# Routing ahead of the shared blocks, and a second mixture whose weights are the stationary operand

## What was changed

In layer 0, the second half's transposes, logits and counts go ahead of the shared up blocks 1 and 2; the key transposes go between the pieces of the first half's `shared_down`; the key split moves from GpSimd to VectorE; the sum with the second half's shared block goes behind the first two norms of the queries. In the second mixture the rows are split into fp16 halves once per token before they are scattered; a block of 128 by 128 gate or up weights is the stationary operand (24 matmuls of 128 columns instead of 6 of 512 and one bias matmul), so that the activations come out with channels on the partitions and go to the down matmul without a transpose; the gate and up biases are added by VectorE from a table per tile; the weight split also sets the gate and up columns apart. The diff, cut to its core:

```diff
@@ -325,12 +333,12 @@
             for e in range(E):
                 sp.dma_start(w2_sb[:, e, 0:HC - 1, :], W2[e, 0:(HC - 1) * P, :].rearrange("(c p) d -> p c d", p=P)).then_inc(w2_in, 16)
             sp.dma_start(w2_sb[0:HR, :, HC - 1, :], W2[:, (HC - 1) * P:H, :].rearrange("e p d -> p e d")).then_inc(w2_in, 16)
-            GB = E * GU // P
-            sp.dma_start(bias_in[:, 0:GB], gate_up_b.rearrange("e j -> (e j)").rearrange("(p c) -> p c", p=P)).then_inc(bias_in_s, 16)
-            sp.dma_start(bias_in[:, GB:], down_b.rearrange("e j -> (e j)").rearrange("(p c) -> p c", p=P)).then_inc(bias_in_s, 16)
+            sp.dma_start(bias_in[:, :], down_b.rearrange("e j -> (e j)").rearrange("(p c) -> p c", p=P)).then_inc(bias_in_s, 16)
             for n in range(E):
                 sp.dma_start(disp1[n * T:(n + 1) * T, :].rearrange("(p r) d -> p (r d)", p=P).rearrange("p (a c) -> p a c", c=2 * RW), empty).then_inc(zero1_out, 16)
 
+            for e in range(E):
+                sp.dma_start(gub[:, e, :, :], gate_up_b[e].rearrange("(m p c) -> p m c", p=P, c=2), allow_slow_non_contiguous=True).then_inc(gub_in, 16)
             sp.wait_ge(disp0_in, 16 * NT)
             for c in range(4):
...
@@ -489,9 +504,7 @@
                         in_=xn[:, i, :], in_offset=None, bounds_check=E * CAP - 1, oob_is_err=False,
                     ).then_inc(disp0_in, 16)
 
-            scatter0(0)
-
-            pool.wait_ge(bias_in_s, 32)
+            pool.wait_ge(bias_in_s, 16)
             src = bias_in[:, :]
             for k in range(3):
                 link(g.tensor_copy(bias_p[:, k, :], src))
@@ -499,15 +512,8 @@
                     link(g.tensor_tensor(bias_r[:, k, :], src, bias_p[:, k, :], ALU.subtract))
                     src = bias_r[:, k, :]
             g.memset(v17[:, :, :, HD:HD + 1], 1.0).then_inc(bias_p_ok, 1)
+            scatter0(0)
             scatter0(1)
-
-            pool.wait_ge(x1_ok, 2)
-            link(g.memset(splk[:, :, :, 3, :], 0.0))
-            g.memset(splk[:, :, :, 3, 0:1], MAX_UNIT).then_inc(aux_ok, 1)
-            for t in range(NT):
-                c = ctx_sb[:, t, :].rearrange("p (h c) -> p h c", h=HEADS)
-                pool.wait_ge(k_hi, t + 1)
-                g.tensor_tensor(splk[:, t, :, 1, :], c, splk[:, t, :, 0, :], ALU.subtract).then_inc(k_lo, 1)
             for p in range(NP2):
                 pool.wait_ge(ctx_in_s[p], 16)
             g.tensor_copy(v17[:, :, :, 0:HD].rearrange("p i h c -> p (i h) c"),
...
@@ -655,15 +661,26 @@
                     act.wait_ge(sh_ok, n - 1)
                 a.activation(thb[:, n % 2, :], ps[:, up_bank(p, m), :], ACT.Tanh, scale=0.5).then_inc(sh_th, 1)
 
+            def k_evac(t):
+                b, j = divmod(t, TPB)
+                act.wait_ge(k_ps, t + 1)
+                a.activation(ktb[:, b, :, j * P:(j + 1) * P], ps16(6), ACT.Copy).then_inc(ktb_act, 1)
+
             x1_evac(0)
+            for t in range(3):
+                k_high(t)
             sh_tanh(0, 0)
             ex0(0)
+            for t in range(3, 5):
+                k_high(t)
+            x1_evac(1)
+            for t in range(5, NT):
+                k_high(t)
+            ex0(1)
             sh_tanh(0, 1)
-            x1_evac(1)
-            ex0(1)
             sh_tanh(0, 2)
-            for t in range(NT):
-                k_high(t)
+            for t in range(0, NT, 2):
+                k_evac(t)
 
             def xd_evac(e):
                 act.wait_ge(xdT_ps, e + 1)
...
@@ -684,7 +701,9 @@
                 act.wait_ge(w_in[w_load[e][0]], 32 * w_load[e][1])
                 if e >= 6:
                     act.wait_ge(w_lo, e - 2)
-                a.activation(split_at(e, 0, 0, WE), stage[e], ACT.Copy, scale=WS).then_inc(w_hi, 1)
+                for dst, src in zip(parts_of(split_at(e, 0, 0, WE), True), parts_of(stage[e], False)):
+                    last = a.activation(dst, src, ACT.Copy, scale=WS)
+                last.then_inc(w_hi, 1)
 
             xd_evac(0)
             xd_evac(1)
...
@@ -748,14 +762,17 @@
             def x_evac(b):
                 misc_evac(("x", b), xrT[:, :, :], ps[:, 7, :].rearrange("p (k t) -> p k t", k=KC))
 
-            def second_copy(b):
-
+            def row_high(b):
                 act.wait_ge(xn_ok, 3 * NT + 2 * b + 2)
                 act.wait_ge(ids_ok, 1)
-                a.activation(xn2[:, 2 * b:2 * b + 2, 0:D], xn[:, 2 * b:2 * b + 2, 0:D], ACT.Copy).then_inc(xn2_ok, 1)
-
-            for t in range(0, NT, 2):
-                k_evac(t)
+                a.activation(halves(xn2, b)[:, 0], xn[:, 2 * b:2 * b + 2, 0:D], ACT.Copy, scale=XS).then_inc(row_hi, 1)
+
+            def second_copy(b):
+
+                act.wait_ge(row_lo, b + 1)
+                act.wait_ge(misc_ps, USE[("x", b)] + 1)
+                a.activation(xn[:, 2 * b:2 * b + 2, 0:D], xn2[:, 2 * b:2 * b + 2, 0:D], ACT.Copy).then_inc(xn2_ok, 1)
...
                 act.wait_ge(gh_ok, t + 1)
-                a.activation(th1[:, t % 2, :], gh[:, t % 2, :], ACT.Tanh, scale=1.702).then_inc(th1_ok, 1)
+                a.activation(th1[:, t % 2], gh[:, t % 2], ACT.Tanh, scale=1.702 * 0.5 / GS).then_inc(th1_ok, 1)
 
             def act_high(t):
                 act.wait_ge(act_ok, t + 1)
                 if t >= 2:
-                    act.wait_ge(aT_ps, t - 1)
+                    act.wait_ge(oe1_ps, t - 1)
                     act.wait_ge(act_lo, t - 1)
-                a.activation(asp[:, t % 2, 0], actv[:, t % 2, :], ACT.Copy).then_inc(act_hi, 1)
-
-            def at_evac(t):
-                if t >= 2:
-                    act.wait_ge(oe1_ps, t - 1)
-                evac(actT[:, t % 2].rearrange("p l k t -> p (l k t)"), ps[:, 4 + t % 2, 0:I].bitcast(FP16), aT_ps, t + 1, aT_ok)
+                a.activation(asp[:, t % 2, 0], actv[:, t % 2], ACT.Copy).then_inc(act_hi, 1)
 
             def mk_evac(t):
                 if t >= 4:
                     act.wait_ge(made1_in[t % 4], 16 * (t // 4))
                 act.wait_ge(oe1_ps, t + 1)
-                a.activation(mk1[:, t % 4, :], ps[:, 6 + t % 2, 0:D], ACT.Copy, scale=1.0 / (WS * WS)).then_inc(mk1_ok, 1)
+                a.activation(mk1[:, t % 4, :], ps[:, 6 + t % 2, 0:D], ACT.Copy, scale=1.0 / OS).then_inc(mk1_ok, 1)
 
             for t in range(3):
                 xt_evac(t)
             tile_tanh(0)
             for t in range(NTILE1 + 2):
+                if t < NTILE1:
+                    act_high(t)
                 if t + 3 < NTILE1:
                     xt_evac(t + 3)
-                if t < NTILE1:
...
@@ -1011,14 +1025,31 @@
             divide(1, 1)
             dve.wait_ge(x1_ok, 2)
             stats(3, 1, 4, 4)
+            def k_evac(t):
+                b, j = divmod(t, TPB)
+                dve.wait_ge(k_ps, t + 1)
+                v.tensor_copy(ktb[:, b, :, j * P:(j + 1) * P], ps16(7)).then_inc(ktb_dve, 1)
+
+            def k_low(tiles):
+                for t in tiles:
+                    c = ctx_sb[:, t, :].rearrange("p (h c) -> p h c", h=HEADS)
+                    dve.wait_ge(k_hi, t + 1)
+                    v.tensor_tensor(splk[:, t, :, 1, :], c, splk[:, t, :, 0, :], ALU.subtract).then_inc(k_lo, 1)
+
+            normal(3, 1, 4, 4)
             route0(0)
-            normal(3, 1, 4, 4)
+            link(v.memset(splk[:, :, :, 3, :], 0.0))
+            v.memset(splk[:, :, :, 3, 0:1], MAX_UNIT).then_inc(aux_ok, 1)
             slots0(0)
+            k_low(range(0, 2))
+            route0(1)
             swiglu_shared(0, 0)
-            route0(1)
             slots0(1)
+            k_low(range(2, NT))
             swiglu_shared(0, 1)
             swiglu_shared(0, 2)
+            for t in range(1, NT, 2):
+                k_evac(t)
             v.memset(bias3[:, :], 0.0).then_inc(zeros_ok, 1)
             residual(0, 2, 4, sho_ps, 1, xs_ok)
 
...
@@ -1047,10 +1075,9 @@
                 swiglu_shared(1, m)
                 if m < 2:
                     split_low(m)
-            for t in range(1, NT, 2):
-                k_evac(t)
-            residual(1, 2, 4, sho_ps, 2, xs_ok)
-            dve.wait_ge(xs_ok, 2)
+            dve.wait_ge(sh_ok, HC * NP2)
+            dve.wait_ge(zero_out, 16 * 2)
+            dve.wait_ge(zero1_out, 16 * E)
             for n in range(4):
                 v.memset(splq[n][:, :, 3, :], 0.0).then_inc(zeros_ok, 1)
...
@@ -1106,6 +1133,11 @@
                                          ixf[:, sl, k:k + 1].to_broadcast([P, 2, E]), ALU.is_equal))
                 v.tensor_tensor(ohb[:, sl, :], oh[:, 0, sl, :], oh[:, 1, sl, :], ALU.add).then_inc(oh1_ok, 1)
 
+            def row_low(b):
+                dve.wait_ge(row_hi, b + 1)
+                v.scalar_tensor_tensor(halves(xn2, b)[:, 1], xn[:, 2 * b:2 * b + 2, 0:D], XS, halves(xn2, b)[:, 0],
+                                       ALU.mult, ALU.subtract).then_inc(row_lo, 1)
+
             def slots1(b):
                 sl = slice(2 * b, 2 * b + 2)
...
@@ -1135,14 +1167,16 @@
             combine0(1)
```

(217 more changed lines are left out.)

71 lines of the change are left out of this document (31 added, 40 removed).

## What the kernel has to compute

```python
# layer 0, mixture: top 1 of 8, H = 352, plus a shared expert
probs = softmax(xt @ Wg); eidx = argmax(probs)
pos = (cumsum(oh) * oh).sum(-1) - 1; keep = pos < C
h = silu(xd @ W1) * (xd @ W3); oe = h @ W2
out = take(oe, flat) * (gate * keep)
shared = (silu(xt @ sw1) * (xt @ sw3)) @ sw2
x = x + tanh(g_ffn[0]) * (out + shared)
# layer 1, attention: 16 heads, causal, keys and values from the context
x = x + tanh(g_xattn[1]) * mha(layernorm(x), ctx, ctx)
# layer 1, mixture: top 2 of 8, I = 256
logits = h @ router_weight.T + router_bias
gate_up = einsum('th,ehj->etj', h, gate_up_proj) + gate_up_proj_bias
gate = minimum(gate_up[..., ::2], 7); up = clip(gate_up[..., 1::2], -7, 7)
act = (up + 1) * gate * sigmoid(1.702 * gate)
expert_out = einsum('eti,eih->eth', act, down_proj) + down_proj_bias
x = x + tanh(g_ffn[1]) * einsum('te,eth->th', scores, expert_out)
```

## The kernel as it stood

| | before |
|---|---|
| time, median of 3 runs | 348.82 us |
| profiled execution: time | 348.68 us |
| profiled execution: span of its instructions | 346.9 us |
| mean granted TensorE clock, share of full speed | 0.868 |
| TensorE matmuls busy | 250.1 us (72%) |
| VectorE busy | 219.7 us (63%) |
| ScalarE busy | 137.0 us (40%) |
| GpSimd busy | 107.3 us (31%) |
| chain that ended last: TensorE, VectorE, DMA | 56%, 24%, 6% |

### Profiler output for the unedited kernel

One profiled execution on the slowest core, in us unless ns is written; L12 is line 12 of the kernel. 1 busy time (PEld: TensorE's weight loads), 2 busy tenths in 40 slices (PEclk: granted clock), 3 DMA queues, 4 the chain that ended last, 5 costly groups with the idle time before them and its releaser, 6 DMA issues.

```text
span 346.9 us, 5978 instructions
## 1 busy us (share of the span) xinstructions
PE 250.1 (72%) x1948; PEld 169.7 (49%) x1956; DVE 219.7 (63%) x550; ACT 137.0 (40%) x257; POOL 107.3 (31%) x163
## 2 busy tenths in 40 slices
PE   1799289948999988078787778773308999999710
PEld 1579264547999547044233344351204666666500
DVE  7899975272322181999778784635654777777416
ACT  1552412141222242225747536623203677666500
POOL 6100111568122200353000105043430466566620
PEclk9999859869999999759999998966557999999865
DMA  6999999915060159000020101010124133310137
GB/s 179 305 392 393 305 359 380 339 62 129 15 206 33 37 160 325 2 2 1 16 80 0 68 26 49 17 61 17 63 66 122 60 88 100 89 53 39 38 115 248
DMA packets 36589, 43.70 MB, mean 126 GB/s; under 512 B 7371, under 2 KB 28406, under 8 KB 36560
## 3 DMA queue, kind: packets, MB, share of 16 engines
q1 hardware_dynamic: 30864, 37.18, 32.8%
q0 software_dynamic: 2640, 6.12, 4.8%
q10 hardware_dynamic: 3056, 0.02, 0.5%
HBM read 25.44 MB, written 18.94 MB: 128 GB/s over the span
## 4 chain that ended last, share of the span: by engine, by line
PE 56%; DVE 24%; DMA 6%; issue 6%; ACT 4%; POOL 2%; SPq 1%; DVEq 0%; POOLq 0%; ACTq 0%
PE ps L1248 43%; DVE arena L1071 4%; PE ps L1466 4%; PE ps L1470 3%; DVE st L865 2%; DVE xn L875 2%; PE ps L1660 2%; PE ps L1633 1%; DVE arena L912 1%; DMA x_sb<-in_x 1%; DVE arena L913 1%; DMA arena<-made 1%; DMA disp<-wts,sidx 1%; DMA ctx_sb<-arena 1%; DVE x_sb L945 1%
## 5 line engine op out<-in xcount | busy, mean ns | idle before, releaser
L1248 PE MATMUL ps<-wts,arena 128*128 (+1 forms) x324 | 66.7, 344 | 1.8 <-issue 0.8
L1248 PEld LDWEIGHTS ps<-wts,arena 128*128 128x128 f16 (+1 forms) x324 | 36.2, 114 | 18.0 <-issue 1.3
L598 ACT ACTIVATE arena<-ps 128x256 f16<-128x256 f32 (+2 forms) x58 | 29.2, 506 | 34.1 <-PE ps L1633 19.0
L469 POOL TENSOR_SCALAR rs<-mv 128x2 f32<-128x2 f32 (+1 forms) x12 | 3.0, 248 | 122.4 <-DVE mv L868 122.2
L1071 DVE TENSOR_REDUCE arena<-ps 128x4 f32<-128x1024 f32 (+1 forms) x24 | 28.9, 1220 | 8.4 <-PE ps L1470 8.4
L570 POOL DMA_INDIRECT made<-arena x23 | 22.8, 991 | 23.0 <-ACT arena L828 22.4
L737 ACT ACTIVATE arena<-ps 128x1024 f32<-128x1024 f32 x24 | 24.3, 1021 | 13.9 <-PE ps L1470 13.5
L1248 PE MATMUL ps<-xT,sw_sb 128*128 128x512 f32 x48 | 24.9, 676 | 0.0
L1248 PE MATMUL ps<-arena,wts 128*128 128x128 f32 x192 | 22.8, 276 | 1.0 <-DVE x_sb L945 1.0
L1248 PEld LDWEIGHTS ps<-arena,wts 128*128 128x128 f32 x192 | 22.1, 192 | 1.3 <-issue 1.2
L565 POOL TENSOR_TENSOR arena<-arena 128x256 f16<-128x256 f32 x23 | 15.8, 685 | 15.8 <-ACT arena L817 15.4
(11 more groups left out here) (218 smaller groups left out, 536.5 us busy)
## 6 DMA issues: line engine op xcount, KB each, us to landing
disp<-zrow SPq DMA_DIRECT2D x9, 1040.0 KB, 13.4
wts<-in_L_ffn_W SPq DMA_DIRECT2D x16, 352.0 KB, 7.4
wts<-in_L_ffn_gate_up_proj SPq DMA_DIRECT2D x8, 512.0 KB, 4.7
arena<-made SPq DMA_DIRECT2D x12, 256.0 KB, 3.7
arena<-disp SPq DMA_DIRECT2D x23, 130.0 KB, 2.1
wts<-in_L_ffn_W SPq DMA_DIRECT2D x8, 256.0 KB, 6.9
wts<-in_L_ffn_down_proj SPq DMA_DIRECT2D x8, 256.0 KB, 5.9
xn<-disp SPq DMA_DIRECT2D x4, 260.0 KB, 3.7
```

What stands on the lines that cost most here:

```text
L598: a.activation(dst, src, ACT.Copy).then_inc(done, 1)
L1248: return t_.matmul(o, lhsT=l, rhs=r, start=start, stop=stop)
```

## On the chip

Slower: a run takes 5.2% more time than it did.

The change makes the kernel slower: 366.03 us (median of 4 runs, 365.11 to 368.53) against 348.56 us for the kernel before in the same comparison (347.69 to 348.94), a ratio of 1.0516 with a 95% interval of 1.046 to 1.0572. Each ratio in this document compares those runs of either kernel that lie within 1.5% of its fastest.

A forecast was written before the change was run, and what follows sets the result against it. TensorE was taken to bound the second mixture, with VectorE becoming a second limit. 348.8 - 9.3 (tiles and end) - 7 (way to the attention) + 1.5 (splits) = 334 us; predicted 335 us, range 326 to 345.

The forecast's parts named there:

- so I count 1.3 to 1.5 us for the 24 and a TensorE period near 2.25 us: Second mixture: 24 gate and up matmuls per tile at the key transposes' rate, weight loads hidden; present period 2.72 us.
- The way in which it could end slower: Second mixture: 24 matmuls at 0.10 us instead of 0.055, period near 3.35 us, about 356 us; chance of slower 0.11.
- 7 less 1.5: Before the second mixture: 7 us gained on the way to the attention, 1.5 us lost to VectorE's new work there.
- VectorE as second limit at 2.2 us a tile, so 2.35 us per tile: Second mixture: VectorE stays near 2.2 us beside TensorE's 2.25, so tiles take 2.35 us.
- the 8 forecast: Second mixture: 0.37 us less in each of some 22 tiles, 8 us gained.
- the 0.37 us: Second mixture: gain per tile, from a 2.72 us period to 2.35 us.
- The end of the last tile, 1.3 us: End of the second mixture: one transpose and its copy leave the last tile's chain, 1.3 us gained.
- The way to the attention, 9 us less 2: Between the mixtures: query transposes start near 138 us instead of 147.83, about 9 us; some 2 us lost before the experts.
- 1.5 us for the row and weight splits in the attention: Attention: VectorE's new row split and weight split in three pieces cost about 1.5 us.

The follow-up runs named there:

- the first half of the change alone: Kernel before with routing ahead of shared blocks, key transposes beside shared down, late sum behind first query norms, buffers moved; second mixture unchanged: ratio 0.9825.
- the three profiles at 0.96: Profiles of the first half of the change alone (341.19 us), and of the changed kernel with fixed addresses (335.05 us) and with four addresses (335.14 us).

## Review

### Why the prediction was wrong

The main cause of the outcome is the cost of run-time addresses in TensorE's queue. Every weight block of the tile's expert needs an instruction that works out its address. The change cut each block's pass from 512 columns to 128 and so raised their number from 5 to 16 for the gate and up matmuls of a tile, while each matmul became four times shorter. The 24 gate and up matmuls of a tile took 2.22 us on the mean of the last 20 tiles; with all their addresses fixed to one expert's weights they took 1.34 us and the kernel 335.05 us, with 4 different run-time addresses a tile 1.47 us and 335.14 us, with 8 different ones 1.71 us and 345.00 us. The tiles, 2.67 us apart before the change, came 3.68 us apart with it and 2.51 with fixed addresses: that made 22.3 us of loss, and 25.7 of the difference to the run with fixed addresses; another 4.7 of that difference is an earlier start of the tiles in that run. With the weight loads at fixed addresses and the 16 run-time addresses moved to the streamed operand it was as slow as the changed kernel (368.47 us against 367.77 us on the same chip).

Point by point:

- The step that failed: "so I count 1.3 to 1.5 us for the 24 and a TensorE period near 2.25 us". It was taken from the key transposes, which load weights for every 128 columns at about 55 ns. That rate was right, and the weight loads do hide: with fixed addresses the 24 ran at 56 ns each. But the transposes have addresses fixed in the program, and the expert's weights don't; 16 address instructions a tile were put at nothing and cost 0.88 us within the 24. The rows of before did not show the price: there 10 address instructions a tile stand between matmuls of 256 and 512 columns (0.1 to 0.2 us each), and TensorE waited 3.0 us in all from 262 to 330 us. That the longer matmuls hid them is the likely reason, and no run tested it.
- The way in which it could end slower was named, each matmul at 0.10 us for its run-time weight address, with 356 us, and given a chance of 0.11. It came so: 92 ns each. Ahead of each group there is also a gap of 0.31 to 0.47 us, which was not counted; its mean is 0.36 us, and 0.07 with fixed addresses, although the tile's expert number is still loaded there. So tiles came 3.68 us apart on average instead of the 3.35 of that case (and the 2.35 of the likely one). The tiles lost 22.3 us where that case had 14, which is 8 of the 10 us by which the time lies above 356; the other 2 are gain of the first half that did not arrive (3.5 us instead of 7 less 1.5).
- VectorE as second limit at 2.2 us a tile, so 2.35 us per tile: not reached in the changed kernel, where VectorE idled 1.70 us in the tile looked at. With fixed addresses the last 20 tiles came 2.49 us apart and all 23 2.51, where the kernel before has 2.72 in its steady stretch and 2.67 over all. So even without address instructions the tiles were worth 3.4 us (from the first tile's gate and up matmuls to the last's 58.76 us before, 55.32 with fixed addresses) and not the 8 forecast. What the rows show there in place of that limit is a loop through VectorE and ScalarE, which the sum left out: VectorE was busy 1.9 us a tile (30.2 of the 40 us from 266 to 306) and waited 0.6 us for ScalarE's tanh, 2.50 us a round. No run tested it. Also, the 0.37 us was taken from the steady period, and the first tiles of before were quicker than that.
- The end of the last tile, 1.3 us: 1.4 us, as forecast.
- The way to the attention, 9 us less 2: the mechanism was right. The query transposes started at 139.73 us (forecast 138), the sum ahead of the experts 3.6 us later than before (allowed for: 2), and the first half of the change alone brought the second mixture 8.1 us forward in its profile and made the whole kernel faster (ratio of times 0.9825, interval 0.9712 to 0.9938, about 6 us). In the changed kernel's profile only 3.5 us arrived, with a granted clock of 0.89 in the attention; the three profiles at 0.96, all from one chip, kept 8 to 9 (254.41, 254.37 and 253.17 against 262.53). Why the clock differed stays open.
- 1.5 us for the row and weight splits in the attention: too much; with the splits and a clock of 0.96 the second mixture began at 254.37 us, without them and at the same clock at 254.41 us.

That the kernel with fixed addresses took the forecast 335 us is in part luck, since its terms are others than forecast: in that profile the tiles start 8.2 us earlier than before (254.37 against 262.53, at a clock that the changed kernel did not get), 22 distances give 3.4 us and the end gives 2.1 (333.2 - 309.69 = 23.5 against 25.6).

### What to carry to other kernels

Where an operand's address depends on a value known only at run time, count the different addresses per unit of work, and not only matmuls and columns: each is an instruction in the queue of the engine. Making blocks smaller to change the order of operands multiplies the addresses and shortens the work between them; here 4 per 24 short matmuls cost 0.13 us, 8 cost 0.37 us and 16 cost 0.88 us. Such a cost lengthens the kernel only where that engine sets the pace: the 0.13 us did not show in the time. When a profile names an engine as releaser that itself idles, look at the issuing engine's own queue, and take the rate of new matmuls from rows whose addresses are made the same way.

### What the runs showed of the hardware

- The price of the address instructions within the 24 matmuls, on the mean of the last 20 tiles: 33 ns each for the first 4 (1.34 to 1.47 us), 61 ns each for the next 4 (1.71 us), 63 ns each from 8 to 16 (2.22 us). Over a whole tile the last 8 cost more, 109 ns each (distance 2.81 to 3.68 us), as the gap ahead of the group then appears in every tile. What in such an instruction takes the time these runs don't show.
- Matmuls of 128 columns with a weight load each ran at 56 ns (24 in 1.34 us, fixed addresses) at a granted clock of 1.00 of full speed (266 to 306 us). The Trainium skill, "TensorE: Matmul & The Clock Gate" (Back-to-back issue gap), gives 81 ns for such a stream in a real kernel and about 56 ns for the gap of isolated matmuls; here the stream keeps the smaller figure.
- The same attention, in programs that are alike up to there, began the tiles between 253.17 and 260.57 us, with a mean granted clock of 0.96 and 0.77 in the stretch of 150 to 195 us.
